# Projecting the queries of two blocks of x at once, with value tiles and x loads reordered, in a transformer layer on eight cores

## The chip, the cores and the metric

The kernel runs on all 8 NeuronCores of one Trainium2 chip. The cores do not talk to each other: core 2b + w takes batch b and, of its 32 tiles of 128 rows, those with number w modulo 2 as its queries; keys and values of a batch are computed by both of its cores. The metric is the device time of the slowest core in microseconds (us).

## The reference, cut to what matters

```python
x = L0_attn_hidden_states                                    # (4, 4096, 1024)
h = _layernorm(x)
qk = h @ Wqk + bqk;  query, key = qk[..., :1024], qk[..., 1024:]
value = h @ Wv + bv
scores = einsum('bhqd,bhkd->bhqk', q, k) / sqrt(64)          # 16 heads of 64, causal mask
x = x + softmax(scores) @ v
y = _layernorm(x)
y = silu(y @ w1.T * s1) * (y @ w2.T * s2)                    # 1024 -> 4096
y = gelu(y @ h1.T * sh1);  y = gelu(y @ h2.T * sh2)          # 4096 -> 4096, twice
x = x + y @ w3.T * s3                                        # 4096 -> 1024
```

## The kernel before

**Work of one core.** The 4096 rows of its batch are 8 blocks (`NBLK`) of 512 rows; in each block, tiles 0 and 2 of 128 rows hold the core's own queries, so a block has 512 keys and values and 256 queries. Four query groups (`NGRP`) of 512 queries follow, each from two blocks.

**Projection.** For block a, TensorE (`pe`) runs `NT` = 24 tiles r of eight accumulating matmuls into three PSUM banks in turn (`pk[r % 3]`): r = 0 to 7 keys (512 columns, a feature chunk of 128 each), r = 8 to 15 queries (256 columns), r = 16 to 23 values (512 columns; row tile t outer, half of the features inner). `bank_free` makes tile r wait until tile r - 3 is evicted. ScalarE (`act`) evicts keys into `kst` (L865) and queries into `qst` (L872), VectorE (`dve`) values into `vst` (L767). GpSimd (`pool`) squares keys and queries (L293, L298) and stores kst, qst and vst to DRAM (`k_sp`, `q_sp`, `v_sp`), all on its own DMA queue, which begins with six weight loads (wk, wq, wv, two halves each). ScalarE's first key eviction of a block waits for the `k_sp` store of the block before.

**Lengths.** `lengths` (L366 on TensorE, after r = 17 and r = 18) sums the squares of each head with a matrix of ones and zeros `ohm`: 16 output rows, one per head. VectorE takes the largest of each row (L621); from these a bound for the softmax of each head is built (`bound_products`, `bound_roots`, `bound_diagonals`, `bound`, `bound_pairs`) instead of a running maximum.

**Layer norm of the next block.** While block a is projected, VectorE takes the statistics of block a + 1 (`ln_stat` at r = 2 to 5, `ln_var` at r = 6), ScalarE the root (`ln_sqrt`, L816, at r = 7), VectorE `ln_nb` (r = 8), ScalarE normalizes four row tiles into `xn_tm` (`ln_tile`, L821, r = 16 to 19), TensorE transposes them (L357, r = 19 to 22) and VectorE copies them into `xn_fm` (L615). The load of x for block a + 2 is one DMA on SyncE's queue (`sp`), issued at r = 20.

**Attention of group 0** (`attention(0, 1)`) is woven in: 68 steps, spread by `first_steps(a, r)` over blocks 2 to 7. A step is one chunk of 128 keys for a pair of heads: `scores` (L393) into `psc0`, exponential on ScalarE (L842) into `ptb`, mask and running sum on VectorE (L652, L659, with L700 and L702 at the end of a pair), `av` (L411), where two matmuls write output partitions 0 to 63 and 64 to 127. Since there is one score buffer, scores of a chunk wait for the exponential of the chunk before.

**Feed-forward.** After block 7, four groups run through w1/w2 (L538), h1, h2 (L559) and w3 (L581), with the weights streamed through `wring`, and the attention of the next group woven in. Each engine runs its own list in order and waits on semaphores.

## Time and profile before

| what | us |
|---|---|
| median of 3 runs | 3196.95 (3195.98 to 3197.18) |
| the profiled execution | 3195.41 |
| its span, slowest core (core 6) | 3193.8 |
| spans of the eight cores | 3183.8 to 3193.8 |
| TensorE busy | 3112.1 |
| VectorE, ScalarE, GpSimd busy | 1109.0, 1574.0, 174.5 |

The span is the time from the first to the last instruction of a core; the time of the execution is a little longer. TensorE (PE) is busy 97% of the span. Times inside a trace count from the span's start. PEld is TensorE's weight load, DVE VectorE, ACT ScalarE, POOL GpSimd, SP SyncE; L366 is line 366. PE ends include the drain of the last matmul, so that neighbouring groups overlap by about 0.1 us, and a few matmul records are missing (x7 stands for 8).

### The profile page before, as it was taken

How to read it: one execution, taken by the hardware profiler on the slowest of the kernel's cores; microseconds unless marked ns; L12 is line 12 of the kernel's file. 1: busy time of each engine (PE TensorE's matmuls, PEld its weight loads, DVE VectorE, ACT ScalarE, POOL GpSimd, SP SyncE). 2: the span in 40 equal slices, each digit the busy share in tenths (PEclk: the TensorE clock that was granted, in tenths of full speed). 3: DMA queues.
4: the chain of work that ended last, by engine and by line, in shares of the span. 5: the costliest groups of instructions: out<-in, count | busy, mean ns of one | idle time of the engine just before them, and what ended most of it. 6: DMA issues, size and time to landing. Idle time of an engine off the chain costs nothing.

```text
span 3193.8 us, 45145 instructions; the slowest of 8 cores (3183.8 to 3193.8 us)
## 1 busy us (share of the span) xinstructions
PE 3112.1 (97%) x16201; PEld 1389.9 (44%) x16514; DVE 1109.0 (35%) x1596; ACT 1574.0 (49%) x1741; POOL 174.5 (5%) x222
## 2 busy tenths in 40 slices
PE   6999999999999999999999999999999999999999
PEld 3544444444444444444444444444444444444444
DVE  2466721333333213444444313555555510000001
ACT  2445434666666136677776136777777523010100
POOL 2333310000000000000000000000000000000000
PEclk9999999999999999999999999999999999999999
DMA  9533164444444553444444553444433354444444
GB/s 185 174 99 111 63 218 150 144 141 158 147 145 164 184 188 133 143 160 144 146 139 145 202 187 128 143 146 152 158 139 119 124 176 148 158 146 157 149 154 145
DMA packets 83044, 480.26 MB, mean 150 GB/s; under 512 B 8592, under 2 KB 14992, under 8 KB 35216
## 3 DMA queue, kind: packets, MB, share of 16 engines
q1 hardware_dynamic: 60528, 396.62, 36.9%
q0 software_dynamic: 22304, 80.75, 8.2%
q8 instruction: 141, 2.31, 0.3%
q14 instruction: 71, 0.58, 0.1%
HBM read 454.27 MB, written 29.36 MB: 151 GB/s over the span
## 4 chain that ended last, share of the span: by engine, by line
PE 94%; DMA 2%; issue 1%; DVE 1%; ACT 1%; DVEq 0%; POOL 0%; ACTq 0%; SPq 0%; POOLq 0%
PE pf L559 55%; PE psc L538 13%; PE psc L393 5%; PE pav L411 4%; PE pf L581 3%; PE psc L581 3%; PE pf L503 2%; DMA wv_bf<-wv 2%; PE pf L488 1%; PE pk L503 1%; PE pf L496 1%; PE pn L366 1%; PE pk L488 1%; PE pk L496 1%; DMA wring<-wall 0%
## 5 line engine op out<-in xcount | busy, mean ns | idle before, releaser
L559 PE MATMUL pf<-bbuf,wring 128*128 128x512 bf16 x3987 | 900.0, 379 | 7.8 <-issue 2.9
L559 PE MATMUL pf<-abuf,wring 128*128 128x512 bf16 x3991 | 899.4, 379 | 8.0 <-issue 3.3
L659 DVE TENSOR_TENSOR sacc<-sacc,ptb 128x1024 f32<-128x1024 f32 (+3 forms) x576 | 605.1, 1051 | 411.5 <-ACT ptb L842 372.0
L842 ACT ACTIVATE ptb<-psc,mbp 128x1024 bf16<-128x1024 f32 (+3 forms) x640 | 599.6, 983 | 207.8 <-PE psc L393 199.6
L559 PEld LDWEIGHTS pf<-abuf,wring 128*128 128x128 bf16 x4096 | 388.8, 98 | 495.6 <-issue 44.4
L559 PEld LDWEIGHTS pf<-bbuf,wring 128*128 128x128 bf16 x4096 | 388.7, 98 | 493.2 <-issue 42.2
L538 PE MATMUL psc<-xn_fm,wring 128*128 128x512 bf16 x2008 | 440.7, 379 | 5.2 <-DMA wring<-wall 1.9
L842 ACT ACT_TABLE_LOAD x194 | 248.9, 1283 | 164.4 <-PE psc L393 161.0
L904 ACT ACT_TABLE_LOAD x190 | 243.8, 1283 | 155.0 <-PE pf L559 152.7
L538 PEld LDWEIGHTS psc<-xn_fm,wring 128*128 128x128 bf16 x2048 | 200.2, 98 | 244.9 <-issue 3.9
L894 ACT ACTIVATE ptb<-psc,c_s 128x512 bf16<-128x512 f32 x128 | 88.0, 687 | 268.5 <-PE psc L538 268.4
L652 DVE TENSOR_TENSOR ptb<-ptb,maskt 128x256 bf16<-128x256 bf16 x256 | 79.9, 312 | 349.2 <-ACT ptb L842 348.8
L716 DVE TENSOR_TENSOR ytmp<-pf,s3b_t 128x512 f32<-128x512 f32 x16 | 11.1, 691 | 543.6 <-PE pf L581 543.6
L904 ACT ACTIVATE abuf<-pf,c_sh 128x512 bf16<-128x512 f32 x128 | 88.0, 687 | 218.5 <-PE pf L559 217.4
L793 DVE TENSOR_TENSOR abuf<-ptb 128x512 bf16<-128x512 bf16 x128 | 54.5, 425 | 392.5 <-ACT ptb L895 385.5
L393 PE MATMUL psc<-qb,kb 64*128 64x512 bf16 (+3 forms) x1280 | 180.7, 350 | 7.0 <-ACT ptb L842 6.9
L904 ACT ACTIVATE bbuf<-pf,c_sh 128x512 bf16<-128x512 f32 x128 | 88.0, 687 | 192.7 <-PE pf L559 191.5
L411 PE MATMUL pav<-ptb,vb 128*64 128x512 bf16 (+3 forms) x1280 | 150.3, 355 | 2.0 <-DVE ptb L652 1.8
L581 PE MATMUL pf<-wring,abuf 128*128 128x512 bf16 x501 | 115.0, 379 | 0.6
L581 PE MATMUL psc<-wring,abuf 128*128 128x512 bf16 x501 | 115.0, 379 | 0.6
L393 PEld LDWEIGHTS psc<-qb,kb 64*128 64x128 bf16 x1280 | 40.6, 94 | 145.7 <-issue 144.6
L411 PEld LDWEIGHTS pav<-ptb,vb 128*64 128x64 bf16 x1280 | 60.0, 109 | 87.1 <-issue 59.9
(92 smaller groups left out, 1538.7 us busy)
## 6 DMA issues: line engine op xcount, KB each, us to landing
wring<-wall SPq DMA_DIRECT2D x352, 1024.0 KB, 5.7
xr<-x_kv SPq DMA_DIRECT2D x8, 2048.0 KB, 10.8
k_sp<-kst POOLq DMA_DIRECT2D x8, 1024.0 KB, 5.2
v_sp<-vst POOLq DMA_DIRECT2D x8, 1024.0 KB, 5.4
kb<-k_sp POOLq DMA_DIRECT2D x8, 1024.0 KB, 6.1
vb<-v_sp POOLq DMA_DIRECT2D x8, 1024.0 KB, 7.0
xr<-x_kv POOLq DMA_DIRECT2D x3, 2048.0 KB, 13.1
kb<-k_sp POOLq DMA_DIRECT2D x8, 768.0 KB, 5.5
```

Source lines behind the costliest of these rows:

```text
L393: ins = tensor.matmul(sc_buf(m)[:, rt * 8 + aw:rt * 8 + 512], keys(n)[rt:rt + 64, c * 128:(c + 1) * 128], qb[rt:rt + 64, hp, aw:512], star ...
L411: ins = tensor.matmul(pav[pi * 64:(pi + 1) * 64, aw:512], values(n)[:, c * 128 + pi * 64:c * 128 + (pi + 1) * 64], ptb[:, (m - 1) % NP, pi ...
L488: ins = tensor.matmul(dst[:], wqk_bf[:, ic, 1024 + r * 128:1152 + r * 128], xn[:, ic, :], start=(ic == 0), stop=(ic == 7))
L503: ins = tensor.matmul(dst[:], xn[:, ic, t * 128:(t + 1) * 128], wv_bf[:, ic, half * 512:(half + 1) * 512], start=(ic == 0), stop=(ic == 7))
L538: ins = tensor.matmul(w12_bank(oc, s_), wt[:, oc % 2, s_, ic, :], xn2_fm[:, ic, :], start=(ic == 0), stop=(ic == 7))
L559: ins = tensor.matmul(pf[oc % 2][:], wt[:, ic, :], src[:, ic, :], start=(ic == 0), stop=(ic == 31))
L581: ins = tensor.matmul(acc3[t], abuf[:, ic, t * 128:(t + 1) * 128], wt[:, j, :], start=(ic == 0), stop=(ic == 31))
L652: vector.tensor_tensor(p_[:, :, aw:aw + 128], p_[:, :, aw:aw + 128], maskt[:, rel % 2:rel % 2 + 1, :].to_broadcast([128, 2, 128]), ALU.mul ...
L659: vector.tensor_tensor(sacc[:, :, aw:512], sacc[:, :, aw:512], p_[:, :, aw:512], ALU.add).then_inc(s_sac, 1)
L842: scalar.activation(halves(ptb[:, (m - 1) % NP, :])[:, :, aw:512], halves(sc_buf(m)[:])[:, :, aw:512], AF.Exp, scale=0.125, bias=mbp[:, n: ...
L894: scalar.activation(su[oc % 2], w12_bank(oc, 0), AF.Silu, scale=scc["s1"][:, oc:oc + 1])
L904: scalar.activation(dst[:, oc, :], pf[oc % 2][:], AF.Gelu, scale=scale[:, oc:oc + 1]).then_inc(s_evh, 1)
```

## The change

- Queries of blocks a - 1 and a are projected together in odd blocks a, with 512 columns; an even block has 16 tiles (keys, values), an odd one 24 (keys, queries, values). `v0(a)` is the first value tile, `nt(a)` the number of tiles; the three banks go round over all blocks.
- Value tiles run half by half (`half` outer, `t` inner); wv is loaded before wq.
- `lengths` writes four strips of 32 output partitions (heads 4q to 4q + 3 in strip q), after r = 9 for keys and, in odd blocks, after the third value tile for queries; one tile `sqr` holds the squares of either. The small tiles for the bound have 128 partitions with it.
- x is loaded in four DMAs with a semaphore each, each as soon as its row tile in xr[1] has been normalized; the statistics run at r = 3 to 6 in even blocks and r = 6 to 9 in odd ones, the root at `v0(a) - 1`, `ln_nb` at `v0(a)`.
- The 68 attention steps are spread evenly over tiles 50 to 147 of 160 (in the trace before: over weighted positions in 192 tiles). The loads of group 0's queries, keys and values stand at r = 0 of block 2 in place of r = 8.

```diff
+    v0 = lambda a: 8 + 8 * (a % 2)
+    nt = lambda a: v0(a) + 8
+    before = lambda a: 16 * a + 8 * (a // 2)
+    pmm_n = lambda a, r: before(a) + r + 1
+    bank = lambda a, r: (before(a) + r) % 3
+
+    tr0 = lambda i: 5 * min(i, NBLK) + min(i, NBLK) // 2 + 4 * max(i - NBLK, 0)
+    tr_n = lambda i, t: tr0(i) + t + 1
+    len_n = lambda a, which: tr0(a) + 4 + which + 1
...
-        def done(s):
-            t = s // NT * 19 + min(s % NT, 8) * 1.125 + max(0, min(s % NT, 16) - 8) * 0.375 + max(0, s % NT - 16) * 0.875
-            return int(68 * min(1.0, max(0.0, (t - 50) / (141 - 50))))
-        return done(NT * a + r + 1) - done(NT * a + r)
+        done = lambda s: int(68 * min(1.0, max(0.0, (s - 50) / (147 - 50))))
+        return done(before(a) + r + 1) - done(before(a) + r)
...
-        sync.dma_start(out=xr[1][:], in_=x_blk(1)).then_inc(s_x, 16)
+        sync.wait_ge(s_xt, xt_n(0, 3))
+        for t in range(4):
+            sync.dma_start(out=xr[1][:, t, :], in_=x_blk(1)[:, t, :]).then_inc(s_x[t], 16)
...
-                if a == 2 and r == 8:
-                    sync.wait_ge(s_qsp, 32)
+                if a == 2 and r == 0:
+                    sync.wait_ge(s_qsp, 16)
...
-                if r == 20 and a + 2 < NBLK:
-                    sync.wait_ge(s_xt, xt_n(a + 1, 3))
-                    sync.dma_start(out=xr[1][:], in_=x_blk(a + 2)).then_inc(s_x, 16)
+                if v0(a) <= r < v0(a) + 4 and a + 2 < NBLK:
+                    t = r - v0(a)
+                    sync.wait_ge(s_xt, xt_n(a + 1, t))
+                    sync.dma_start(out=xr[1][:, t, :], in_=x_blk(a + 2)[:, t, :]).then_inc(s_x[t], 16)
...
-                             (s_wq, wqk_bf[:, :, 0:1024], wqk_d[:, 0:1024]),
-                             (s_wv, wv_bf[:], wv_d)):
+                             (s_wv, wv_bf[:], wv_d),
+                             (s_wq, wqk_bf[:, :, 0:1024], wqk_d[:, 0:1024])):
...
-                gp.wait_ge(s_tr, len_n(a - 1, 1))
+                gp.wait_ge(s_tr, len_n(a - 1, (a - 1) % 2))
             for kc in range(8):
-                gp.wait_ge(s_kev, 16 * a + kc + 1)
-                gp.tensor_tensor(ksq[:, kc, :], kst[:, kc, :], kst[:, kc, :], ALU.mult).then_inc(s_ksq, 1)
+                gp.wait_ge(s_kev, 8 * a + kc + 1)
+                gp.tensor_tensor(sqr[:, kc, :], kst[:, kc, :], kst[:, kc, :], ALU.mult).then_inc(s_ksq, 1)
             gp.dma_start(out=k_sp.rearrange("h p s -> p h s")[:, :, a * 512:(a + 1) * 512], in_=kst[:]
                          ).then_inc(s_ksp, 16)
-            for qc in range(8):
-                gp.wait_ge(s_kev, 16 * a + 8 + qc + 1)
-                gp.tensor_tensor(qsq[:, qc, :], qst[:, qc, :], qst[:, qc, :], ALU.mult).then_inc(s_ksq, 1)
-            gp.dma_start(out=q_sp[a // 2][:, :, a % 2 * 256:(a % 2 + 1) * 256], in_=qst[:]).then_inc(s_qsp, 16)
+            if a % 2 == 1:
+
+                gp.wait_ge(s_tr, len_n(a, 0))
+                for qc in range(8):
+                    gp.wait_ge(s_qev, 8 * (a // 2) + qc + 1)
+                    gp.tensor_tensor(sqr[:, qc, :], qst[:, qc, :], qst[:, qc, :], ALU.mult).then_inc(s_qsq, 1)
+                gp.dma_start(out=q_sp[a // 2], in_=qst[:]).then_inc(s_qsp, 16)
...
-            sq, w = ((ksq, 512), (qsq, 256))[which]
-            tensor.wait_ge(s_ksq, 16 * a + 8 * (which + 1))
+            if which == 0:
+                tensor.wait_ge(s_ksq, 8 * (a + 1))
+            else:
+                tensor.wait_ge(s_qsq, 8 * (a // 2 + 1))
             tensor.wait_ge(s_xf, len_n(a, which) - 1)
-            for kc in range(8):
-                ins = tensor.matmul(pn[0:16, 0:w], ohm[:, kc, :], sq[:, kc, :], start=(kc == 0), stop=(kc == 7))
+            for odd in range(2):
+                for q4 in range(4):
+                    ins = tensor.matmul(pn[32 * q4:32 * q4 + 32, :], ohm[:, odd, :], sqr[:, 2 * q4 + odd, :],
+                                        start=(odd == 0), stop=(odd == 1), skip_group_check=True)
...
-                elif r < 16:
+                elif r < v0(a):
                     qc = r - 8
-                    if a == 0 and qc % 4 == 0:
+                    if a == 1 and qc % 4 == 0:
                         tensor.wait_ge(s_wq[qc // 4], 16)
                     for ic in range(8):
-                        mine = xn[:, ic, :].rearrange("p (t w q) -> p t w q", w=2, q=128)[:, :, 0, :]
-                        ins = tensor.matmul(dst[:, 0:256], wqk_bf[:, ic, qc * 128:(qc + 1) * 128], mine,
+                        mine = xn_fm[:, :, ic, :].rearrange("p n (t w q) -> p n t w q", w=2, q=128)[:, :, :, 0, :]
+                        ins = tensor.matmul(dst[:], wqk_bf[:, ic, qc * 128:(qc + 1) * 128], mine,
                                             start=(ic == 0), stop=(ic == 7))
                 else:
-                    t, half = (r - 16) // 2, r % 2
+                    half, t = (r - v0(a)) // 4, (r - v0(a)) % 4
...
-                if a == 2 and r == 2:
+                if a == 2 and r == 1:
                     bound(1, 0, 1)
-                if 17 <= r < 19:
-                    lengths(a, r - 17)
-                if 19 <= r < 23:
-                    tensor.wait_ge(s_xf, tr_n(a + 1, r - 19) - 1)
-                    ln_transposes(a + 1, r - 19, xn_tm, pbt)
+                if r == 9:
+                    lengths(a, 0)
+                if a % 2 == 1 and r == v0(a) + 2:
+                    lengths(a, 1)
+                if v0(a) + 3 <= r < v0(a) + 7:
+                    t = r - v0(a) - 3
+                    tensor.wait_ge(s_xf, tr_n(a + 1, t) - 1)
+                    ln_transposes(a + 1, t, xn_tm, pbt)
...
-                if r == 2 and i < NBLK:
-                    vector.wait_ge(s_x, 16 * i)
-                if 2 <= r < 6 and i < NBLK:
-                    ln_stat(i, x_of(i), 2 * r - 4)
-                    ln_stat(i, x_of(i), 2 * r - 3)
-                if r == 2 and a == 2:
-                    bound_pairs(1, 0, 1)
-                if r == 8 and i == NBLK:
+            for r in range(nt(a)):
+                st0 = 3 + 3 * (a % 2)
+                if st0 <= r < st0 + 4 and i < NBLK:
+                    t = r - st0
+                    vector.wait_ge(s_x[t], 16 * (i + 1))
+                    ln_stat(i, x_of(i), 2 * t)
+                    ln_stat(i, x_of(i), 2 * t + 1)
+                if r == 12 and i == NBLK:
                     vector.drain()
                     for k in range(8):
                         ln_stat(i, x_of(i), k)
-                if r == (6 if i < NBLK else 8):
+                if r == (st0 + 3 if i < NBLK else 12):
                     ln_var(i)
-                if r == (8 if i < NBLK else 10):
+                if a == 2 and r == 1:
+                    bound_pairs(1, 0, 1)
+                if r == 9:
+                    lengths(a, 0)
+                if r == v0(a):
                     ln_nb(i, rs_n(i))
-                if r == 16 and a == 0:
+                if r == 8 and a == 0:
                     vector.wait_ge(s_bv, 16)
-                if r == 16 and a == 2:
+                if r == 8 and a == 2:
                     vector.wait_ge(s_const, 32)
-                if r >= 16:
-                    t, half = (r - 16) // 2, r % 2
+                if r >= v0(a):
+                    half, t = (r - v0(a)) // 4, (r - v0(a)) % 4
...
-                elif r < 16:
+                elif r < v0(a):
                     qc = r - 8
                     scalar.wait_ge(s_pmm, pmm_n(a, r))
-                    if a >= 1 and qc == 0:
-                        scalar.wait_ge(s_qsp, 16 * a)
-                    scalar.activation(qst[:, qc, :], pk[r % 3][:, 0:256], AF.Identity, bias=bqk_c[:, qc:qc + 1]
-                                      ).then_inc(s_kev, 1)
-                elif r < 20:
-                    if r == 16:
+                    if a >= 3 and qc == 0:
+                        scalar.wait_ge(s_qsp, 16 * (a // 2))
+                    scalar.activation(qst[:, qc, :], pk[bank(a, r)][:], AF.Identity, bias=bqk_c[:, qc:qc + 1]
+                                      ).then_inc(s_qev, 1)
+                elif r < v0(a) + 4:
+                    if r == v0(a):
                         scalar.wait_ge(s_tr, tr_n(a, 3))
-                    ln_tile(i, x_of(i), xn_tm, r - 16)
-                if r == (7 if i < NBLK else 9):
+                    ln_tile(i, x_of(i), xn_tm, r - v0(a))
+                if r == v0(a) - 1:
```

## Rows read from the trace of the kernel before

**Rows 1.** The page's head.
```profile
span 3193.8 us, 45145 instructions; the slowest of 8 cores (3183.8 to 3193.8 us)
```

**Rows 2.** Windows, core 6: length, busy PE PEld DVE ACT POOL, clock, DMA share, GB/s.
```profile
21.36:81.72 60.36, 46.97 (x237) 23.57 (x242) 14.10 (x28) 13.69 (x21) 14.83 (x18) 0.89 0.93 190
...
75.00:80.00 5.00, 5.00 (x43) 3.00 (x42) 2.76 (x5) 0.00 (x0) 0.00 (x0) 1.00 0.01 3
...
81.72:121.12 39.40, 39.19 (x237) 21.68 (x240) 16.98 (x33) 14.11 (x22) 15.60 (x19) 1.00 0.33 110
...
121.12:428.20 307.08, 284.31 (x1829) 149.16 (x1857) 196.19 (x352) 142.89 (x201) 103.57 (x114) 0.97 0.36 118
...
274.35:324.20 49.85, 47.92 (x328) 25.16 (x334) 36.63 (x65) 26.99 (x38) 19.28 (x19) 1.00 0.36 112
...
430.00:3193.00 2763.00, 2735.82 (x13862) 1191.49 (x14136) 870.92 (x1142) 1396.70 (x1489) 33.93 (x60) 1.00 0.45 154
```

**Rows 3.** TensorE's waits, 0 to 480 us: total, times, longest.
```profile
PE pk L496 <- ACT qst L872: 12.3, 3, 7.3
...
PE psc L393 <- ACT ptb L842: 6.0, 3, 3.5
PE pk L503 <- DMA wv_bf<-wv: 4.2, 1, 4.2
PE pf L496 <- ACT qst L872: 2.3, 1, 2.3
```

**Rows 4.** TensorE's timeline in block 1, the two calls of lengths (L366).
```profile
106.06 1.89 PE L366 MATMUL pn<-ksq,ohm 128*16 128x512 bf16 x8
107.89 1.90 PE L503 MATMUL pf<-wv_bf,xn_fm 128*128 128x512 bf16 x8
109.72 1.04 PE L366 MATMUL pn<-qsq,ohm 128*16 128x256 bf16 x8
...
110.69 1.90 PE L503 MATMUL pf<-wv_bf,xn_fm 128*128 128x512 bf16 x8
```

**Rows 5.** TensorE's timeline in block 0: start, length, work, wait before it.
```profile
34.24 3.62 PE L488 MATMUL pf<-xn_fm,wqk_bf 128*128 128x512 bf16 x16
38.94 1.03 PE L496 MATMUL pk<-xn_fm,wqk_bf 128*128 128x256 bf16 x8 [1.08 <-DMA wqk_bf<-wqk]
...
48.98 1.86 PE L496 MATMUL pk<-xn_fm,wqk_bf 128*128 128x256 bf16 x8 [7.25 <-ACT qst L872]
```

**Rows 6.** TensorE's timeline at 1503 us, one group of av (L411), two strips.
```profile
1503.31 1.05 PE L411 MATMUL pav<-ptb,vb 128*64 128x512 bf16 x8
```

**Rows 7.** VectorE's and ScalarE's timelines in block 0.
```profile
42.33 4.84 DVE L595 BATCH_NORM_STATS2 stats<-xr 128x6 f32<-128x512 f32 x8 [21.92 <-DMA xr<-x_kv]
...
48.26 0.20 ACT L816 ACTIVATE rstd<-rec 128x4 f32<-128x4 f32 x1 [9.62 <-DVE rec L605]
```

**Rows 8.** Tile views of wqk_bf, k_sp and xr, and DMA issues: the head's transfers.
```profile
L282 POOL DMA_DIRECT2D wqk_bf<-wqk x4: 893/900/1037, 9.8 to 12.5; - x4
...
DMA to landing us min/median/max: 11.5/22.2/36.8
...
L294 POOL DMA_DIRECT2D k_sp<-kst x1: 952/952/952, 39.8 to 39.8; - x1
...
DMA to landing us min/median/max: 27.1/27.1/27.1
...
L247 SPq DMA_DIRECT2D xr<-x_kv x1: 379/379/379, 61.0 to 61.0; - x1
...
xr<-x_kv SPq DMA_DIRECT2D x1, 2048.0 KB, 14.2
```

**Rows 9.** ScalarE's and TensorE's timelines in block 6, the root (L816).
```profile
344.83 1.28 ACT L816 ACT_TABLE_LOAD   x1 [1.54 <-DVE rec L605]
...
348.47 0.29 PE L393 MATMUL psc<-qb,kb 64*128 64x128 bf16 x2 [3.46 <-ACT ptb L842]
```

**Rows 10.** Tile view of s_lo: shortest, median, longest of eight in ns.
```profile
L702 DVE TENSOR_TENSOR s_lo<-sacc,s_hi x8: 1225/1476/1903, 175.0 to 389.1; 128x1024 bf16<-128x1024 f32 x8
```

More of the change, by code:

```diff
@@ L19 @@
 NP = 6
-NT = 24
 def _build(exact):
@@ L53, in _build @@
     s3b = sb("s3b_t", [128, D], F32)
[L54 to L57 removed]
+    kn, qn = sb("kn", [128, NBLK], F32), sb("qn", [128, NGRP], F32)
+    kg = sb("kg", [128, NGRP], F32)
+    m2, msm = sb("m2", [128, NGRP], F32), sb("msm", [128, NGRP], F32)
+    dg = sb("dg", [128, NGRP, 16], BF16)
     mb = sb("mb", [128, 64], F32)
@@ L83, in _build @@
     xn_tm = sa("xn_tm", [128, 4, 1024], BF16)
-    xn_fm = [sa(f"xn_fm{i}", [128, 8, 512], BF16) for i in range(2)]
+    xn_fm = sa("xn_fm", [128, 2, 8, 512], BF16)
     kst = sa("kst", [128, 8, 512], BF16)
-    qst = sa("qst", [128, 8, 256], BF16)
+    qst = sa("qst", [128, 8, 512], BF16)
     vst = sa("vst", [128, 8, 4, 128], BF16)
-    ksq = sa("ksq", [128, 8, 512], BF16)
-    qsq = sa("qsq", [128, 8, 256], BF16)
+    sqr = sa("sqr", [128, 8, 512], BF16)
     bvb = sa("bvb_t", [128, 1024], F32)
-    ohm = sa("ohm", [128, 8, 16], BF16)
+    ohm = sa("ohm", [128, 2, 32], BF16)
     kb0 = [sa(f"kb0_{i}", [128, 1024], BF16) for i in range(2)]
@@ L137, in _build @@
     s_wk, s_wq, s_wv = two("s_wk"), two("s_wq"), two("s_wv")
-    s_x0 = [sem(f"s_x0_{t}") for t in range(4)]
-    s_x = sem("s_x")
+    s_x = [sem(f"s_xk{t}") for t in range(4)]
     s_rec, s_rstd, s_nb = sem("s_rec"), sem("s_rstd"), sem("s_nb")
     s_xt, s_tr, s_xf = sem("s_xt"), sem("s_tr"), sem("s_xf")
-    s_pmm, s_kev, s_vev = sem("s_pmm"), sem("s_kev"), sem("s_vev")
-    s_ksq, s_ksp, s_qsp, s_vsp = sem("s_ksq"), sem("s_ksp"), sem("s_qsp"), sem("s_vsp")
+    s_pmm, s_kev, s_qev, s_vev = sem("s_pmm"), sem("s_kev"), sem("s_qev"), sem("s_vev")
+    s_ksq, s_qsq, s_ksp, s_qsp, s_vsp = sem("s_ksq"), sem("s_qsq"), sem("s_ksp"), sem("s_qsp"), sem("s_vsp")
     s_m2, s_msm, s_dg, s_mbm, s_mbp = sem("s_m2"), sem("s_msm"), sem("s_dg"), sem("s_mbm"), sem("s_mbp")
@@ L204, in sp @@
         for t in range(4):
-            sync.dma_start(out=xr[0][:, t, :], in_=x_blk(0)[:, t, :]).then_inc(s_x0[t], 16)
+            sync.dma_start(out=xr[0][:, t, :], in_=x_blk(0)[:, t, :]).then_inc(s_x[t], 16)
         sync.dma_start(out=bqk_c[:], in_=bqk_d).then_inc(s_bq, 16)
@@ L229, in sp @@
         for a in range(NBLK):
-            for r in range(NT):
+            for r in range(nt(a)):
                 if a == 1 and r == 21:
@@ L478, in pe @@
         for a in range(NBLK):
-            xn = xn_fm[a % 2]
+            xn = xn_fm[:, a % 2, :, :]
             tensor.wait_ge(s_xf, tr_n(a, 3))
-            for r in range(NT):
+            for r in range(nt(a)):
                 bank_free(a, r)
-                dst = pk[r % 3]
+                dst = pk[bank(a, r)]
                 if r < 8:
@@ L618, in lengths @@
         def lengths(a, which):
-            dst, w = ((kn, 512), (qn, 256))[which]
+            dst = qn[:, a // 2:a // 2 + 1] if which else kn[:, a:a + 1]
             vector.wait_ge(s_tr, len_n(a, which))
-            vector.tensor_reduce(dst[:, a:a + 1], pn[0:16, 0:w], AX.X, ALU.max).then_inc(s_xf, 1)
+            vector.tensor_reduce(dst, pn[:], AX.X, ALU.max).then_inc(s_xf, 1)
         def bound_products(g0, g1):
@@ L725, in dve @@
         vector.drain()
-        for kc in range(8):
-            vector.memset(ohm[0:64, kc, 2 * kc:2 * kc + 1], 1.0)
-            vector.memset(ohm[64:128, kc, 2 * kc + 1:2 * kc + 2], 1.0)
+        for odd in range(2):
+            vector.memset(ohm[0:64, odd, 2 * odd:2 * odd + 1], 1.0)
+            vector.memset(ohm[64:128, odd, 2 * odd + 1:2 * odd + 2], 1.0)
         vector.drain().then_inc(s_ini, 1)
@@ L741, in dve @@
             i = a + 1
-            for r in range(NT):
-                if r == 2 and i < NBLK:
-                    vector.wait_ge(s_x, 16 * i)
-                if 2 <= r < 6 and i < NBLK:
-                    ln_stat(i, x_of(i), 2 * r - 4)
-                    ln_stat(i, x_of(i), 2 * r - 3)
-                if r == 2 and a == 2:
-                    bound_pairs(1, 0, 1)
-                if r == 8 and i == NBLK:
+            for r in range(nt(a)):
+                st0 = 3 + 3 * (a % 2)
[5 more added lines that the diff above has]
+                if r == 12 and i == NBLK:
                     vector.drain()
@@ L858, in act @@
             i = a + 1
-            for r in range(NT):
+            for r in range(nt(a)):
                 if r < 8:
```

69 lines of the change are left out of this document (34 added, 35 removed).

## The prediction

> **What bounds the kernel now.** I read the span first, then a table of windows, then TensorE's waits, then the timelines of the places that these name. The span is 3193.8 us on the slowest core [rows 1]. The windows [rows 2] split it: from 430 us on (the feed-forward part) TensorE is busy 2736 of 2763 us at a granted clock of 1.00, and no edit touches that part. All that can move lies ahead of 428.2 us, in the projection of eight blocks of x. There are three kinds of block. Block 1 (81.72 to 121.12) runs alone, without a stall, and takes 39.40 us. Block 0 (21.36 to 81.72) takes 60.36 us for the same work at a clock of 0.89: 21 us are lost. Blocks 2 to 7, with the attention of query group 0 woven in, take 307.08 us at 0.97. The waits [rows 3] say what is lost. TensorE waited 12.3 us for ScalarE's evictions of queries into qst (7.3 of them once, in block 0, so 5.0 later), 2.3 us more for the same, 6.0 us for exponentials, and 4.2 us for the value weights. So the path is TensorE's own stream, plus a head in which it waits for others.
>
> **Price list.** In block 1 [rows 4] a call of lengths for keys takes 107.89 - 106.06 = 1.83 us (8 matmuls of 512 columns, one after the other), one for queries 110.69 - 109.72 = 0.97 us: 2.80 a block. A projection tile of eight 512-column matmuls takes 1.73 us (two of them are the 3.46 us to which the row of 34.24 us leads, whose 3.62 us include the drain of the last) [rows 5]. 16 such tiles are 27.7 us; of the 39.40 us [rows 2] that leaves, less 2.8, 8.9 us for the eight 256-column query tiles and the 32 transposes, some 7.1 and 1.8.
>
> **Queries of two blocks at once.** Two times eight 256-column tiles (14.2 us) become eight 512-column tiles (13.8 us): 0.4 us a pair. The columns are the same, since the 256-column matmuls already ran at the pace of their columns. What changes is ScalarE's pace, below.
>
> **Lengths.** 16 calls become 12 (8 for keys, 4 for queries), and each writes four strips of 32 output partitions, four matmuls at a time. The trace has no four-strip case; the nearest is the attention's product with V, two strips of 64 [rows 6]: eight 512-column matmuls in 1.05 us from the first start to the last end, where a lengths call so measured takes 1.89 [rows 4]; the next work starts 0.06 us before that end, so 0.98 and 1.83 count. Side by side in twos, eight times 0.213 us are 0.85, and the change of form costs the other 0.13 us. Bounds for the new call: 1.83 us (strips of 32 do not overlap) and 0.43 + 0.13 = 0.56 us (four side by side). I take 0.56, by that row: 12 x 0.56 = 6.7 us against 8 x 2.80 = 22.4, so 15.7 us less, 3.9 a pair. The Trainium skill ("TensorE: Matmul & The Clock Gate", Part 3: Packing small matmuls) gives 2.38 times for three column strips, short of three. At that efficiency an estimate is 0.54 + 0.13 = 0.67 us a call and 1.3 us less gain; the two-strip row here is nearer to ideal (0.85 of 0.98 us), and the measurement will decide.
>
> A pair of blocks without stalls therefore takes 78.8 - 0.4 - 3.9 = 74.5 us. Three pairs (blocks 2 to 7) save 12.9 us. The new odd block takes 24 x 1.73 + 2 x 0.56 + 1.8 = 44.4 us.
>
> **The head.** Now wv is loaded ahead of wq, and block 0 has no queries. Keys end at about 37.7 us as before, and the first half of wv takes wq's slot, which let TensorE go on at 38.94 [rows 5]. Value tiles 0 to 3 need only that half, because half is now the outer loop. Tile 3 needs a bank that VectorE frees, and VectorE first serves block 1's statistics: x of block 1 was there at 42.33, eight statistics took 4.84, and ScalarE's root came at 48.26 [rows 7]. That is what held the queries until 48.98 [rows 5]. Loaded by tile, only the last tile's statistics (1.2 us) follow the landing: root at about 44.9, first value eviction at 45.2, tile 3 at 46.0, done with its transposes at 48.2. The second half of wv takes the slot of wq's second half, 12.5 + 36.8 = 49.3 us [rows 8], plus some 1.7 us because x of block 2 now leaves from 46.4 on (it left at 61.0 [rows 8]): 51.0. Four tiles and three sets of transposes: block 0 ends at 59.3.
>
> Now a moved wait. ScalarE's first key eviction of block 1 overwrites kst, so it waits for the store k_sp of block 0. That store left at 39.8 and took 27.1 us, to 66.9 [rows 8], as it is queued behind all six weight loads on POOL's queue. Before, block 1 began at 81.7 and hid it. The DMA engines were full until about 74 us and idle (0.01) from 75 on [rows 2]; the same bytes less one query store must pass before the key store is done, with x of block 2 pushed ahead of it. x of block 1 with 14.2 us [rows 8] in the same crowd stretched the two halves of wq to 21 us where the halves of wv took 13, which is some 7 us for 2 MB. I put k_sp's landing at 72, with bounds of 67 (as before) and 75. Queued behind the ScalarE wait are all key evictions; TensorE runs three tiles into its three banks (59.3 to 64.5), then stands until 72.8. The idle stretch will cost the clock: block 0's two long gaps cost about 2.5 us each in slow matmuls. Block 1 ends at 72.8 + 44.4 - 5.2 + 2.5 = 114.5, against 121.1: 6.6 us gained. If the store did not hold, it would end at 59.3 + 44.4 = 103.7: 17.4 us gained. The Trainium skill ("DMA: Bandwidth & Descriptors", Queues, rings and completion order) says that each DMA engine serves its queues in turn, packet by packet; by that x of block 2 passes first and the store last, an estimate of 72 again, and without it the bound of 67 would save 5 us more.
>
> **Stalls in blocks 2 to 7.** Waits of 5.0 + 2.3 + 6.0 = 13.3 us [rows 3] and the clock: 0.97 over 307 us [rows 2] is 6% of the time at 1.2 instead of 2.4 GHz, about 18 us at half pace, 9 lost. Together 22.5 us. Most of it has one cause, seen in block 6 [rows 9]: ScalarE waits at r = 7 for VectorE's reciprocal, loads the table of the root at 344.83, loads that of the exponential again, and only then comes to exponential and queries; TensorE, whose query tiles of 0.87 us fill three banks at once, stood 3.46 us. In odd blocks the root now comes at r = 15, nine tiles behind the statistics, and query tiles take 1.73 us, so these gaps go. In even blocks it stays at r = 7, with statistics one tile later, and ScalarE then waits at r = 8 (formerly r = 16) for nb, so behind it stand the four xn_tm tiles and the exponentials. The banks are no problem there (tiles 8 to 10 need only key evictions), but scores of the next chunk wait for an exponential: 2 to 4 us in each of blocks 4 and 6. In odd blocks the root's two table loads (2.6 us) still delay an exponential, by about 1 us; 1 us for the clock. I keep 9 us of the 22.5, with 3 and 25 as bounds: 13.5 gained.
>
> The earlier q_sp, K and V loads of group 0 (SP at r = 0 of block 2) and the constants are due about 20 us later, in tile 11; costed at nothing, and up to 5 us if they are late. The key squares must be ready by r = 9: POOL needs 1.04 us each against 1.73 a tile, so nothing. The other edits (wider reductions over 128 partitions, diagonals) are off the path.
>
> **Sum.** 6.6 + 12.9 + 13.5 = 33.0 us. Span 3193.8 - 33.0 = 3160.8; the profiled execution's time is 1.6 us above its span (3195.4), and the median of the runs 1.5 above that, so 3163.9.
>
> **Rivals.**
> - *The key store does not hold block 1.* Speaks for it: its landing is inferred. Against: the queue order and the full engines. 10.8 us more gain: 3153.
> - *Strips of 32 do not overlap.* For: no row shows four. Against: two do. 12 x (1.83 - 0.56) = 15.2 us less gain: 3179.
> - *VectorE becomes the bound in even blocks.* An even block lasts some 36 us. VectorE is busy 17 us in block 1, without attention, and 36.6 in block 5, with about 14 of the 68 attention steps [rows 2]: 1.4 us a step. The new even block has 11 steps, so 17 + 15.4 = 32.4 us of 36. Its operations with two SBUF inputs already stretch from 1.2 to 1.9 us [rows 10] beside POOL's squares. Stretched so in part, stalls stay at 25 instead of 9 us: 3180. The Trainium skill ("SBUF — State Buffer", on the shared port pair) says that VectorE operations with two SBUF inputs and GpSimd's reads lock each other out for whole instructions; the row agrees that it happens, at 0.7 us a piece.
> - *Slower than before.* The same mechanism through and through: VectorE late in every value tile of blocks 2 to 7. There are 48 such tiles. It decides once each is late by more than (33.0 + 6.4) / 48 = 0.8 us after all slack. Against: in block 5 VectorE was busy 36.6 of 49.85 us and TensorE 47.9 [rows 2].
>
> **How the numbers follow.** Forecast 0.56, store does not hold 0.14, strips 0.08, VectorE 0.17, slower 0.03, no change 0.02. The range takes in the first rival's side with fewer stalls (3148) and the two costly ones (3181). A measurement of this kernel tells from no change what exceeds 0.2%, 6.4 us. Nearly all cases lie beyond it: faster 0.94, same 0.03, slower 0.03.
>
> **What the profile would show.** Right: the first value matmul near 39 us; a wait of 8 us for kst in block 1's fourth key tile near 64.5 us; block 2 from about 114; a lengths call of about 0.6 us; the first feed-forward matmul near 395; the rest as long as before. Wrong if lengths take 1.8 us, if block 2 starts near 104, or if TensorE's waits for ScalarE or VectorE after that exceed 15 us.

## The result, and the profile after

The changed kernel took 3170.1 us (3167.4 to 3170.1), the kernel before 3195.98 beside it: a ratio of 0.9915, 95% interval 0.99 to 0.9929, so faster by 0.85%. 3163.9 with a range of 3148 to 3181 was forecast. The profiled execution has a span of 3165.9 us where [rows 1] has 3193.8: 27.9 us less, where 33.0 was the sum. Here and below the times are those of executions in which no core showed a lowered clock for long, and where the profiled one was not among them, its trace is read up to 200 us only, where it does not differ.

The windows of the changed kernel answer to [rows 2]: block 0, block 1, blocks 2 to 7, the feed-forward part (length, busy PE, PEld, DVE, ACT, POOL with counts, granted clock, DMA share, GB/s).

```profile
21.19:60.08 38.89, 35.06 (x169) 15.75 (x170) 13.81 (x27) 10.35 (x13) 9.21 (x9) 0.91 1.09 214
60.08:114.04 53.96, 46.43 (x242) 20.94 (x241) 16.10 (x32) 15.71 (x22) 18.80 (x19) 0.94 0.54 147
114.04:401.44 287.40, 270.98 (x1643) 121.64 (x1641) 194.97 (x346) 138.86 (x177) 90.44 (x87) 0.98 0.41 124
401.44:3165.00 2763.56, 2756.77 (x14145) 1192.54 (x14145) 870.68 (x1142) 1396.71 (x1489) 34.77 (x61) 1.00 0.46 154
```

Block 2 starts at 114.04 instead of 121.12 us: 7.1 us from the head. Blocks 2 to 7 take 287.40 instead of 307.08: 19.7 us. The rest is as long as before within 1.1 us. 26.4 us were forecast for blocks 2 to 7, so the whole miss is there.

These are the slowest cores, 4 here and 6 before. The eight cores of one execution differ: in the changed kernel block 2 starts at 110.5 to 114.0 us and blocks 2 to 7 take 284.4 to 287.5 (median 286.4); in the kernel before 116.7 to 121.1 and 303.4 to 307.1 (median 304.3). TensorE's waits in blocks 2 to 7 are nearly the same on every core (11.3 us for exponentials on all eight). What differs is how many matmuls run slow behind these waits: 3 to 6 us by core.

TensorE's waits up to 410 us, against [rows 3] (total, times, longest). The wait for qst is gone altogether, that for exponentials has nearly doubled:

```profile
...
PE psc L411 <- ACT ptb L867: 11.3, 5, 5.1
PE pf L506 <- ACT kst L890: 7.5, 1, 7.5
PE pk L521 <- DVE vst L791: 3.8, 1, 3.8
PE pf L506 <- DMA wqk_bf<-wqk: 2.3, 1, 2.3
PE pav L429 <- DVE ptb L673: 2.0, 2, 1.6
PE pbt L366 <- DVE xn_fm L636: 1.3, 3, 0.5
...
PE pbt L366 <- DVE qn L642: 0.7, 1, 0.7
```

The kernel before had waits for VectorE too, in blocks 2 to 7 (121.12 to 428.2 us):

```profile
PE pav L411 <- DVE ptb L652: 1.8, 2, 1.5
...
PE pz L424 <- DVE s_lo L702: 1.4, 1, 1.4
PE pbt L357 <- DVE xn_fm L615: 1.2, 1, 1.2
...
PE pf L488 <- DVE xn_fm L615: 0.5, 1, 0.5
```

The head on TensorE's timeline (start, length, work, idle time before it), against [rows 5]. Values start at 37.02 without a wait; the fourth value tile waits for VectorE's first eviction; block 1's fourth key tile waits for kst. Behind both waits eight matmuls take 3.57 us instead of 1.89:

```profile
37.02 1.89 PE L521 MATMUL pk<-wv_bf,xn_fm 128*128 128x512 bf16 x8
...
46.84 3.57 PE L521 MATMUL pk<-wv_bf,xn_fm 128*128 128x512 bf16 x8 [3.83 <-DVE vst L791]
...
72.95 3.57 PE L506 MATMUL pf<-xn_fm,wqk_bf 128*128 128x512 bf16 x8 [7.53 <-ACT kst L890]
```

ScalarE's eviction of that tile, and the tile view of k_sp's stores, against [rows 8]. The store of block 0 was issued at 39.1 and landed 32.9 us later, at 72.0:

```profile
72.12 0.69 ACT L890 ACTIVATE kst<-pf,bqk_c 128x512 bf16<-128x512 f32 x1 [21.39 <-DMA k_sp<-kst]
```
```profile
L300 POOL DMA_DIRECT2D k_sp<-kst x2: 926/939/952, 39.1 to 85.4; - x2
DMA to landing us min/median/max: 5.1/19.0/32.9
```

A call of lengths in block 1, against [rows 4]: from 86.87 to 87.42, 0.55 us where it was 1.83. The two tiles ahead of it take 3.55 us to its start; that is 0.10 more than the 3.45 that two tiles take in the run with full width below, which has no change of form; I put the 0.10 down to it.

```profile
83.32 3.62 PE L514 MATMUL pf<-xn_fm,wqk_bf 128*128 128x512 bf16 x16
86.87 0.61 PE L378 MATMUL pn<-sqr,ohm 128*32 128x512 bf16 x8
87.42 1.90 PE L514 MATMUL pk<-xn_fm,wqk_bf 128*128 128x512 bf16 x8
```

The place where most is left lies in block 4, at its first value tile, against [rows 9]. ScalarE waits for VectorE's reciprocal, loads two tables around the root, and only then comes to the exponential; TensorE stands 5.05 us, then runs slow. First ScalarE's timeline, then TensorE's:

```profile
226.73 1.28 ACT L841 ACT_TABLE_LOAD   x1 [2.35 <-DVE rec L626]
228.03 0.21 ACT L841 ACTIVATE rstd<-rec 128x4 f32<-128x4 f32 x1
228.25 1.28 ACT L867 ACT_TABLE_LOAD   x1
229.54 1.11 ACT L867 ACTIVATE ptb<-psc,mbp 128x1024 bf16<-128x1024 f32 x1
```
```profile
230.80 0.50 PE L411 MATMUL psc<-qb,kb 64*128 64x384 bf16 x2 [5.05 <-ACT ptb L867]
...
231.69 3.57 PE L521 MATMUL pk<-wv_bf,xn_fm 128*128 128x512 bf16 x8
```

### The profile page after: what moved, and what is told of

Same layout as the page of the kernel before. It is cut to its first block, busy times and chain, and to the rows that moved or that the text cites. A ratio compares the mean times of both kernels' runs of the same rounds, so it can differ in the third digit from the quotient of the medians.

```text
span 3165.9 us, 44747 instructions; the slowest of 8 cores (3159.7 to 3165.9 us)
## 1 busy us (share of the span) xinstructions
PE 3113.3 (98%) x16226; PEld 1354.0 (43%) x16226; DVE 1105.5 (35%) x1576; ACT 1568.3 (50%) x1709; POOL 158.8 (5%) x186
## 3 DMA queue, kind: packets, MB, share of 16 engines
q1 hardware_dynamic: 60864, 396.63, 37.6%
## 4 chain that ended last, share of the span: by engine, by line
PE 96%; DMA 2%; ACT 1%; DVE 1%; issue 1%; DVEq 0%; POOL 0%; SPq 0%; ACTq 0%; POOLq 0%
PE pf L580 57%; PE psc L559 14%; PE psc L411 5%; PE pav L429 4%; PE pf L602 3%; PE psc L602 3%; PE pf L506 2%; PE pf L521 2%; PE pk L506 1%; PE pf L514 1%; DMA k_sp<-kst 1%; PE pk L521 1%; DMA wring<-wall 0%; PE pz L442 0%; PE pk L514 0%
## 5 line engine op out<-in xcount | busy, mean ns | idle before, releaser
L580 PE MATMUL pf<-bbuf,wring 128*128 128x512 bf16 x4096 | 910.2, 379 | 0.0
L580 PE MATMUL pf<-abuf,wring 128*128 128x512 bf16 x4096 | 909.9, 379 | 0.0
L673 DVE TENSOR_TENSOR ptb<-ptb,maskt 128x256 bf16<-128x256 bf16 x256 | 80.4, 314 | 356.4 <-ACT ptb L867 356.3
L411 PE MATMUL psc<-qb,kb 64*128 64x512 bf16 (+3 forms) x1280 | 180.8, 350 | 12.4 <-ACT ptb L867 12.3
L411 PEld LDWEIGHTS psc<-qb,kb 64*128 64x128 bf16 x1280 | 40.7, 94 | 153.5 <-issue 152.2
```

Source lines behind the costliest of these rows:

```text
L411: ins = tensor.matmul(sc_buf(m)[:, rt * 8 + aw:rt * 8 + 512], keys(n)[rt:rt + 64, c * 128:(c + 1) * 128], qb[rt:rt + 64, hp, aw:512], star ...
L580: ins = tensor.matmul(pf[oc % 2][:], wt[:, ic, :], src[:, ic, :], start=(ic == 0), stop=(ic == 31))
L673: vector.tensor_tensor(p_[:, :, aw:aw + 128], p_[:, :, aw:aw + 128], maskt[:, rel % 2:rel % 2 + 1, :].to_broadcast([128, 2, 128]), ALU.mul ...
```

## The experiments

Each is the changed kernel with the edit shown. The kernel before, beside them, took 3192 to 3200 us, so a difference of 2 or 3 us between two runs' times says little; such differences are read from the traces. The table has the eight cores of each profiled execution (with the key store alone, of the six whose clock stayed up): the start of block 2, and the length of blocks 2 to 7.

| run | block 2 starts | blocks 2 to 7 take | median |
|---|---|---|---|
| kernel before | 116.7 to 121.1 | 303.4 to 307.1 | 304.3 |
| changed kernel | 110.5 to 114.0 | 284.4 to 287.5 | 286.4 |
| key store on SyncE's queue | 100.5 to 105.9 | 284.4 to 289.2 | 286.1 |
| full width | 113.3 to 117.6 | 291.4 to 292.1 | 291.7 |
| early statistics | 111.2 to 116.0 | 281.4 to 284.7 | 284.7 |
| no root | 111.1 to 115.7 | 274.5 to 276.2 | 274.7 |
| key store, early statistics | 101.8 to 107.4 | 281.4 to 286.3 | 282.3 |
| exp(0.5 ln r) | 110.8 to 114.6 | 274.1 to 274.2 | 274.1 |
| the same, key store | 99.3 to 106.2 | 273.4 to 275.3 | 273.9 |
| the same, key store, early statistics | 99.0 to 106.2 | 271.4 to 271.5 | 271.4 |

### What holds block 1, and what the order of the loads is worth

**The key store of block 0 from SyncE's queue** instead of POOL's, behind the x loads and ahead of nothing that waits:

```diff
 (sp)   sync.dma_start(out=bvb[:], in_=bvb_d).then_inc(s_bv, 16)
+       sync.wait_ge(s_kev, 8)
+       sync.dma_start(out=k_sp.rearrange("h p s -> p h s")[:, :, 0:512], in_=kst[:]).then_inc(s_kh, 16)
 (pool) - store of k_sp for a = 0; the waits for it go to s_kh
```

> The changed kernel, but block 0's store of kst to k_sp leaves from SyncE's queue as soon as the eight keys are evicted, so that it no longer stands behind the six weight loads. Theory (the key store holds block 1): ScalarE's first key eviction of block 1, at 72.1 us in the changed kernel, comes at about 62, TensorE's wait of 7.5 us in block 1 is gone and so are its slow matmuls (about 2 us); block 2 starts near 104 instead of 114.0, and the time falls by 8 to 10 us, to about 3161. Rival (it is the full DMA engines that hold it, whatever the order): the store lands near 72 from the other queue as well, and the time stays at 3170 within 3.

3158.2, 3160.7 and 3161.4 us, some 8 less than the changed kernel. The store landed within 19.2 us of its issue at 37.6; the wait is gone, block 1 runs from 60.10 to 104.63 (44.53 us; the forecast for it was 44.4). TensorE's timeline where 72.95 stood before, and the start of block 2:

```profile
63.55 3.62 PE L512 MATMUL pf<-xn_fm,wqk_bf 128*128 128x512 bf16 x16
...
104.63 1.89 PE L512 MATMUL pf<-xn_fm,wqk_bf 128*128 128x512 bf16 x8
```

9.4 us sooner than 114.04: the wait for kst (7.53) and the slow matmuls behind it (3.57 - 1.89 = 1.7), within 0.2 us. From slowest core to slowest core it is 8.2 us (105.9 for 114.0). So the store's place in the queue was the bound of the head, as forecast, and not the bytes.

**Query weights ahead of value weights again:**

```diff
+                            (s_wq, wqk_bf[:, :, 0:1024], wqk_d[:, 0:1024]),
                             (s_wv, wv_bf[:], wv_d),
-                            (s_wq, wqk_bf[:, :, 0:1024], wqk_d[:, 0:1024])):
```

> The changed kernel with wq loaded ahead of wv again; block 0 still has no queries. Theory (the order of the loads is worth the first value tile): the first value matmul moves from 37.0 to about 56 us, the second half of wv comes at about 68, block 0 ends near 77 and block 1 near 77 + 44 = 121 without a wait for the key store, so 7 us more than now: 3177. Rival (the key store sets the end of block 1 anyway): block 1 ends at 114 to 116 and the time is 3170 to 3172.

3179.1 to 3180.9 us: 12 us slower than the changed kernel. The first value matmul waits until 61.96:

```profile
61.96 1.44 PE L521 MATMUL pk<-wv_bf,xn_fm 128*128 128x512 bf16 x3 [23.98 <-DMA wv_bf<-wv]
```

Block 0 ends at 81.16, block 2 starts at 125.69, 11.7 us after 114.04. The key store's wait is then covered, which pays back 9 of the 21 us by which block 0 is longer. The theory held in kind; its price (7 us) was too low, as block 0 ended at 81.2 and not at 77.

**VectorE waits for all four tiles of x ahead of the first statistics,** as if x came whole:

```diff
+                   if t == 0:
+                       for k in range(4):
+                           vector.wait_ge(s_x[k], 16 * (i + 1))
-                   vector.wait_ge(s_x[t], 16 * (i + 1))
```

> The changed kernel, but VectorE waits for all four tiles of a block's x before its first statistics, as if x were loaded whole. Theory (loading x by tile is hidden now): the first value eviction of block 0 moves from 46.0 to about 49.6, TensorE's wait before the fourth value tile from 3.8 to about 7.4 us, the end of block 0 from 60.1 to about 63, but block 1 still stands for the key store until 72.9, and the time stays at 3170 within 2. Rival (the tiles are worth their own time): the time rises by 3 to 4 us. Blocks 2 to 7 should not differ, since their x has landed long before.

3165.5 to 3167.4 us, as the changed kernel. TensorE's timeline: block 0 ends 3.8 us later (63.91 for 60.08), but the wait for kst shrinks from 7.53 to 2.96 and ends at nearly the same time (72.21 for 72.95):

```profile
51.06 3.57 PE L521 MATMUL pk<-wv_bf,xn_fm 128*128 128x512 bf16 x8 [7.52 <-DVE vst L793]
...
63.91 1.89 PE L506 MATMUL pf<-xn_fm,wqk_bf 128*128 128x512 bf16 x8
...
72.21 2.73 PE L506 MATMUL pf<-xn_fm,wqk_bf 128*128 128x512 bf16 x8 [2.96 <-ACT kst L892]
```

Loading x by tiles is worth 3.8 us where it acts, and nothing at the end, as long as the store sets when block 1 goes on.

### What the strips of 32 columns are worth

**Both matmuls of a strip one after the other,** instead of four strips in turn:

```diff
-            for odd in range(2):
-                for q4 in range(4):
+            for q4 in range(4):
+                for odd in range(2):
```

> The changed kernel with the two loops of lengths swapped: the two matmuls of one strip of 32 partitions follow each other, so that neighbours use the same strip in half of the cases. Same matmuls, same result. Theory (strips run side by side only where neighbours differ): a call takes 4 x 2 x 0.213 = 1.7 us if each pair holds up the next strip, at least 1.1 us if the second of one strip overlaps the first of the next, against 0.55 now; 12 calls, so 6 to 15 us more, 3177 to 3185. Rival (the gain of lengths comes from fewer output rows or from the shorter weight loads): a call stays at 0.55 us and the time at 3170.

3166.0 to 3167.7 us. A call still takes 0.55 us (TensorE's timeline, 86.14 to 86.69):

```profile
86.14 0.62 PE L378 MATMUL pn<-sqr,ohm 128*32 128x512 bf16 x8
86.69 1.90 PE L514 MATMUL pk<-xn_fm,wqk_bf 128*128 128x512 bf16 x8
```

My theory that neighbours must go to different strips fell: the order within a call does not matter. The time is the rival's, but its reasons (fewer output rows, shorter weight loads) are not it: the calls before had 16 output rows and weights of 16 columns, all in one strip, and took 1.83 us [rows 4]. What is left is that strips of one call run side by side; how many of them have to differ was not varied by itself.

**All 128 output columns in every matmul** (the identity as weights, so lengths are replaced by sums of single squares):

```diff
-            for odd in range(2):
-                for q4 in range(4):
-                    ins = tensor.matmul(pn[32 * q4:32 * q4 + 32, :], ohm[:, odd, :], sqr[:, 2 * q4 + odd, :],
-                                        start=(odd == 0), stop=(odd == 1), skip_group_check=True)
+            for kc in range(8):
+                ins = tensor.matmul(pn[:], ident[:], sqr[:, kc, :], start=(kc == 0), stop=(kc == 7))
```

> The eight matmuls of each lengths call write 128 output columns each instead of strips of 32 (with the identity as weights, so lengths are replaced by sums of single squares; the rest of the kernel runs on these). They then can't lie side by side, as if strips of 32 did not overlap. Theory, the strips are worth their whole difference wherever a call lies on TensorE's own stream: a call takes 1.7 to 1.85 us instead of 0.56, 12 calls, less those in the head that lie in a wait: 12 to 15 us slower than the changed kernel, 3180 to 3183 us. Rival, the calls partly fill time in which TensorE would wait anyway (for exponentials in blocks 2 to 7): the waits shrink as the calls grow, and it is 4 to 9 us slower, 3172 to 3177 us.

3175.1 to 3178.0 us, 8 us slower than the changed kernel, short of the theory's 12 to 15 and inside the rival's 4 to 9. A call takes 1.73 us (87.39 to 89.12), with no change of form ahead of it (83.94 to 87.39 is 3.45), so the strips save 1.73 - 0.65 = 1.08 us a call:

```profile
83.94 3.62 PE L512 MATMUL pf<-xn_fm,wqk_bf 128*128 128x512 bf16 x16
87.39 1.89 PE L377 MATMUL pn<-sqr,identb 128*128 128x512 bf16 x8
89.12 1.24 PE L512 MATMUL pk<-xn_fm,wqk_bf 128*128 128x512 bf16 x5
```

For the nine calls of blocks 2 to 7 that is 9.7 us, but these blocks take 291.74, 4.3 more than 287.40. Not as the rival had it: the waits for exponentials are the same (11.3 us, five times). Block 3 is even 0.9 us shorter, with two calls that are 1.08 longer: the changed kernel's waits for VectorE in that block, 1.60 and 0.40 for a mask (L673) and 0.70 for the maximum of the lengths (L642), are not there. So in block 3 the short calls only made TensorE wait for VectorE. In block 6 the slow matmuls (1.4 us) behind the same wait are missing. That belongs to the scatter of the cores: by the medians of the table the blocks are 5.3 us longer.

### Where the stall of blocks 2 to 7 is from

Two theories: A, VectorE's reciprocal is late, since its statistics in even blocks begin at tile 3 though it is idle for 3.81 us in the block's first tiles; B, the two table loads around the root hold the exponential.

**Statistics of even blocks from tile 0:**

```diff
-                st0 = 3 + 3 * (a % 2)
+                st0 = 6 * (a % 2)
```

> VectorE's statistics of even blocks begin at tile 0 instead of 3, so its reciprocal can be ready before the root needs it. In the changed kernel ScalarE waited 2.35 us for it in block 4 (226.73 us), then loaded two tables (2.6 us), and TensorE waited 5.05 us for the exponential behind them (230.80). Theory A, VectorE's late reciprocal is half of what is left of the stall in even blocks: ScalarE's wait for the reciprocal in blocks 4 and 6 falls below 0.5 us, TensorE's wait falls to at most 2.7 us, and blocks 2 to 7 take 4 to 8 us less than 287.4. Theory B, the table loads alone hold TensorE and the wait for VectorE was slack: TensorE's wait stays at 4 us or more, blocks 2 to 7 within 2 us of 287.4. Rival: VectorE has no room at tiles 0 to 2 (masks and sums of the exponentials), and the early statistics hold TensorE there instead: 2 to 6 us slower.

3164.2 to 3169.8 us. TensorE's wait in block 4 falls from 5.05 to 2.72, as A had it; the other waits (1.80, 2.16, 1.96) are the same to the hundredth. ScalarE goes from the key's eviction to the table load without a wait. In block 6 it had not waited for the reciprocal in the changed kernel either, which A had assumed. Blocks 2 to 7 take 284.68: 2.7 us less (1.8 by the medians), all of it in block 4 (41.22 for 43.96), and less than the 4 to 8 that A asked; the runs' times don't show it. So A holds in one of the three even blocks. TensorE's timeline in block 4:

```profile
231.07 0.34 PE L411 MATMUL psc<-qb,kb 64*128 64x384 bf16 x2 [2.72 <-ACT ptb L867]
```

**The root left out** (ScalarE copies the reciprocal, so that it switches no tables):

```diff
-  scalar.activation(rstd4[...], rec4[...], AF.Sqrt)
+  scalar.activation(rstd4[...], rec4[...], AF.Sqrt if i > NBLK else AF.Identity)
```

> The square root of the normalisation in the projection is left out (ScalarE copies the reciprocal in its place, which needs no table), so that the two table loads around each root are gone and all else stays. It prices them. Theory B, the table loads (1.28 us each, two per block, 2.6 us) are most of what is left: TensorE's waits for exponentials in blocks 2 to 7 fall from 11.3 us to under 4 us, the slow matmuls after them go too, and blocks 2 to 7 take 6 to 12 us less than 287.4. Theory A, VectorE's late reciprocal: even blocks keep a wait of 2 to 3 us, only odd blocks lose theirs (1.8 and 2.2 us), 3 to 6 us less. Rival, the attention steps themselves are late (too many exponentials a tile): within 2 us.

3156.1 to 3157.8 us. The waits for exponentials fall from 11.3 to 2.8 us, and blocks 2 to 7 take 274.69, 12.7 less than 287.40 (11.7 by the medians): B, at or just above the upper end of the 6 to 12 it asked. What is left in block 4 is ScalarE's wait of 2.37 us for the reciprocal, which is A's part (ScalarE's timeline):

```profile
226.69 0.20 ACT L841 ACTIVATE rstd<-rec 128x4 f32<-128x4 f32 x1 [2.37 <-DVE rec L626]
226.88 1.11 ACT L867 ACTIVATE ptb<-psc,mbp 128x1024 bf16<-128x1024 f32 x1
```

**Key store and early statistics together:**

> Two edits together: block 0's key store from SyncE's queue (tried alone before: block 2 starts at 104.6 instead of 114.0 us, about 8 us in the runs) and the statistics of even blocks three tiles earlier. If the gains are of separate places they add up: 8 plus 4 to 8 us, 3152 to 3156 us (theory A). By theory B the second edit brings nothing: 3159 to 3161 us, as with the key store alone. Rival, they disturb each other, as the shorter head brings x and weights later against the tiles: 3161 us or more.

3157.5 to 3158.8 us. Block 2 starts at 105.73, blocks 2 to 7 take 286.28; block 4 keeps its gain (41.19), but block 3 is 1.7 us longer, as eight matmuls behind the 1.6 us wait for a mask now run slow (3.56 us). On the slowest core the two bring 9.4 us up to the feed-forward part (401.44 less 392.01) instead of 9.4 + 2.7. But that core is the only one of the eight with these slow matmuls in block 3, and three cores of the changed kernel have them behind the same wait. By the medians of the cores the feed-forward part starts 9.7 us sooner with the key store alone, 1.0 with the statistics alone and 11.4 with both (387.7 for 399.1). So the gains add up in the median core. The times of the runs, some 2 us below those with the key store alone, are too near to say it.

**The root as exp(0.5 ln r),** which computes the same with the table of the exponentials:

```diff
+            if i > NBLK:
                 scalar.activation(rstd4[...], rec4[...], AF.Sqrt).then_inc(s_rstd, 1)
+            else:
+                scalar.activation(rstd4[...], rec4[...], AF.Ln)
+                scalar.drain()
+                scalar.activation(rstd4[...], rstd4[...], AF.Exp, scale=0.5).then_inc(s_rstd, 1)
```

> The root of blocks 0 to 8 is computed as exp(0.5 ln(r)), the same numbers in two activations of four columns each (0.2 us each in the trace) in place of one square root. One table holds both functions, and it also serves the attention's exponentials, so ScalarE switches tables nowhere in blocks 2 to 7. If the table loads are the cost (theory B, as the run with the root left out has shown: blocks 2 to 7 took 274.7 instead of 287.4 us), this keeps the gain less 0.3 us a root: blocks 2 to 7 take 275 to 278 us, the runs come to 3156 to 3161 us. Rival: the run without a root gained because ScalarE had no root at all to do, or because a different table makes the exponentials slower: blocks 2 to 7 above 281 us.

3154.5 to 3156.0 us; blocks 2 to 7 take 274.15, both a little below what was expected. ScalarE still loads a table twice in them, of ten times in the changed kernel: ahead of block 2's root and for the square root of the bound in block 7, since the bound keeps its square root. The expectation had said nowhere. ScalarE's timeline at the same place in block 4 has no table load; two activations of 0.2 us stand between the reciprocal and the exponential, whose 1.11 us is as before:

```profile
224.54 0.21 ACT L844 ACTIVATE rstd<-rec 128x4 f32<-128x4 f32 x1 [2.36 <-DVE rec L626]
224.81 0.20 ACT L846 ACTIVATE rstd<-rstd 128x4 f32<-128x4 f32 x1
225.01 1.11 ACT L872 ACTIVATE ptb<-psc,mbp 128x1024 bf16<-128x1024 f32 x1
```

**That, with the key store on SyncE's queue:**

> Logarithm and exponential for the root, and block 0's key store from SyncE's queue. The two stalls lie in different places (head; blocks 2 to 7). Adding up: 9 us from the head on top of the run with logarithm and exponential, 3147 to 3152 us. Rival, one gain uses up the other (x, keys and values of group 0 or the first feed-forward weights arrive late once everything is 21 us earlier): 3153 us or more, and TensorE then waits for a DMA behind 105 us.

3145.2 to 3147.7 us, 9 less again; block 2 starts at 106.18. Up to 430 us TensorE waits for one DMA behind 105 us, a load of feed-forward weights, for 0.6 us at 409.89; of the rival no more than that came.

**And with the statistics of even blocks from tile 0:**

> As the run before, and the statistics of even blocks from tile 0. With the tables gone, what is left of TensorE's wait for an exponential in block 4 (2.45 us in the run without a root) is ScalarE's wait for VectorE's late reciprocal, and early statistics take it away with the slow matmuls behind it (3.56 instead of 1.89 us for eight): 2 to 5 us less than without, 3143 to 3149 us (theory A for what is left). Rival: VectorE, busy with masks and sums at tiles 0 to 2, gives the time back there: within 2 us of the run before.

3142.8 to 3143.9 us, ratio to the kernel before 0.9839 (0.9822 to 0.9856): the fastest here, some 25 us below the changed kernel. Block 4 takes 38.04 us instead of 41.81. ScalarE no longer waits for the reciprocal there, TensorE 0.24 us for the exponential, and the eight matmuls behind it run at full pace (one wait of 0.79 us follows, 3 us later). The timelines of ScalarE and of TensorE, and the windows of block 1 and of blocks 2 to 7:

```profile
214.33 0.20 ACT L851 ACTIVATE rstd<-rec 128x4 f32<-128x4 f32 x1
214.60 0.20 ACT L853 ACTIVATE rstd<-rstd 128x4 f32<-128x4 f32 x1
214.79 1.11 ACT L879 ACTIVATE ptb<-psc,mbp 128x1024 bf16<-128x1024 f32 x1
```
```profile
216.05 0.34 PE L417 MATMUL psc<-qb,kb 64*128 64x384 bf16 x2 [0.24 <-ACT ptb L879]
...
216.74 1.89 PE L527 MATMUL pk<-wv_bf,xn_fm 128*128 128x512 bf16 x8
```
```profile
61.69:106.22 44.53, 44.53 (x241) 20.68 (x240) 16.04 (x32) 17.41 (x24) 18.93 (x19) 1.00 0.68 184
106.22:377.61 271.39, 264.99 (x1643) 120.47 (x1641) 195.71 (x346) 128.83 (x175) 90.32 (x87) 1.00 0.41 129
```

The window now has a granted clock of 1.00 where the changed kernel had 0.98, and the eight cores, which differed by 3.1 us in it, now agree within 0.1. The early statistics are worth 3.9 us here (275.32 less 271.39) and 2.7 beside the table loads; by the medians 2.5 and 1.8. The two differ by less than the cores do.

## Why the prediction was right or wrong, step by step

- **Queries and values.** Right. An odd block without stalls takes 44.53 us (forecast 44.4).
- **Lengths.** 0.55 us a call (forecast 0.56). With the change of form on both sides a call costs 0.65; the old ones, read the same way on TensorE's timeline, 1.92 and 1.07. 8 x 2.99 - 12 x 0.65 = 16.1 us less, against 15.7. The rival of strips that don't overlap is out. What the sum left out is that part of this gain meets VectorE: measured from the other side, the strips are worth 8 us at the end, not 12 x 1.08 = 13.
- **The head.** Right in its places: first value matmul 37.0 (39), fourth value tile 46.8 (46.0), block 0's end 60.1 (59.3), k_sp's landing 72.0 (72), TensorE's restart 72.95 (72.8), block 2 at 114.04 (114.5), slow matmuls 1.7 us (2.5). The rival in which the store does not hold is out; the run with the store on another queue shows what it would have given.
- **Stalls in blocks 2 to 7.** This is the term that was mis-sized: "I keep 9 us of the 22.5". I summed the idle times of TensorE's timeline and the excess of slow matmuls over full pace, in both kernels. Before: 18.3 of waits and 7.4 of slow matmuls, 25.7 us. After: 11.3 for exponentials, 4.0 for VectorE, 4.9 of slow matmuls, 20.2 us. (What counts as slow moves the two sums by up to 1 us each, their difference by less.) So 5.5 us went, not 13.5. With 13.3 for lengths and query tiles this makes 18.8 of the 19.7 us measured; 0.9 is not assigned. The step had the mechanism and three sizes wrong. Block 4 waits 5.05 us where 2 to 4 was said, and odd blocks about 2 where 1 was said (1.80, 2.16), as on ScalarE the root's two loads (2.56 us) stand ahead of the exponential, and in block 4 behind VectorE's lateness (2.35). The waits for VectorE (mask, copies of xn_fm, maximum of the lengths) were costed at nothing; they were 4.9 us before and 4.0 after. And the clock was put at 1 us, though three of the waits (5.05, 2.16 and 1.96 us) are followed by slow matmuls that cost 1.4 to 1.7 each. Behind the wait of 1.80 none are slow, so the length of the wait alone does not decide it.
- **The signs.** One of the prediction's own signs of being wrong came: TensorE's waits for ScalarE and VectorE in blocks 2 to 7 are 11.3 + 4.0 = 15.3 us, where more than 15 was to mean that the account was wrong. It points at this same term. The feed-forward part starts at 401.4 where 395 was said.
- **The sum.** The stalls took 8.0 us from the forecast gain. The head (0.5), lengths and query tiles (0.4), the 0.9 that is not assigned and the feed-forward part (1.1) gave 2.9 back, which nobody forecast, so that 27.9 came out for 33.0. That the time is as near as 6 us is in part luck.
- **VectorE as the bound** (rival, 3180). The stalls left, 20 us, are nearer to this rival's 25 than to the 9 kept, but its reason is not the one: without the root's table loads blocks 2 to 7 lost 12.7 us, with VectorE's work unchanged. VectorE is busy 30.26 of the 43.96 us of block 4, and with its statistics three tiles earlier its lateness there was gone while every other block stayed as long. It was late by its order of work, not by its load; it was forecast busy 32.4 us.
- **Earlier loads of group 0.** Costed at nothing, and no wait of TensorE names them.

## What to carry to other kernels

A change that widens tiles in front of a slower engine moves the stall to whatever that engine does next. Ask of each engine's order what stands ahead of the next thing TensorE needs: here six roots of four columns, with ten table loads around them, 12.8 us of ScalarE, cost TensorE 12 to 13 us of its time, slow matmuls behind the waits included. Look for the same function from the table that is in place already. A store that frees a buffer belongs on a queue that is not full of loads. And when TensorE's own work is made shorter, see at each place which engine it meets next.
